# A two-layer attention and expert network: second-pair corners masked by VectorE, no shared exponentials in the causal layer, and sums joined by TensorE

## The diff under test

VectorE no longer makes exponentials in the causal layer, and there the second pair's values are multiplied in their own step (LATE 0). GpSimd clears the corners of the first pair only; VectorE clears those of the second by a product with a triangle of ones. After the first expert network TensorE sums x and the two expert outputs by products with the identity, and ScalarE copies the sums to x. The projection's bias is spread over the partitions once and added by GpSimd in the dense layer. ScalarE's queue writes and reads the rows of the first queries. The pass over row maxima is a loop of instructions, over operands of 128 rows with cleared spare rows, instead of unrolled code. In the dense layer the shared steps of three segments move, banks and the order of VectorE's work between the layers change, and several semaphores are shared by both layers.

```diff
-QK_BANKS = (2, 4, 6, 2)
+QK_BANKS = (2, 4, 2, 4)
-LATE = 3
+LATE = (0, 3)
...
-        if n:
-            take = t in ((2, 11, 14) if i == 0 and b > 0 else (2, 5, 8, 11, 14))
-        else:
-            take = b > 0 and t < TPB * b and t in ((), (3,) if i == 0 else (1, 3) if i == 3 else (3,),
-                                                  (4, 7) if i == 0 else (1, 4, 7),
-                                                  (4, 7, 10) if i == 0 else (1, 4, 7, 10))[b]
+        if n == 0 or st < 2 or st > len(STEPS[n]) - 8:
+            continue
+        if t in ((2, 5, 13) if i == 0 and b > 0 else (2, 5, 8, 11, 14)):
...
-    return 0 if n == 0 and SEGS[STEPS[n][st][0]][0] == 0 else min(LATE, (left + 1) // 2)
+    return min(LATE[n], (left + 1) // 2)
...
# GpSimd, corners, and the bias in place of its join
-                    for pr in range(2):
-                        corner = probs[pr][:, st % (RING0, RING1)[pr], :, 0:P]
-                        pool.wait_ge(attn[0]["ex"], 2 * st + pr + 1)
+                    corner = probs[0][:, st % RING0, :, 0:P]
+                    pool.wait_ge(attn[0]["ex"], 2 * st + 1)
...
-            def join_sums():
-                for g in range(NBLK):
-                    ts = slice(TPB * g, TPB * (g + 1))
-                    pool.wait_ge(choices_in[g], 32)
-                    pool.tensor_tensor(chosen[0][:, ts, :], chosen[0][:, ts, :], chosen[1][:, ts, :], ALU.add).then_inc(s_half, 1)
-                    pool.wait_ge(s_half, g + 1)
-                    pool.tensor_tensor(x[:, ts, :], x[:, ts, :], chosen[0][:, ts, :], ALU.add).then_inc(s_sum, 1)
+            def add_bias():
+                for b in range(NBLK):
+                    ts = slice(TPB * b, TPB * (b + 1))
+                    pool.wait_ge(s_z[2], b + 1)
+                    pool.wait_ge(attn[1]["ex"], 20 + 24 * b)
+                    pool.tensor_tensor(x[:, ts, :], x[:, ts, :],
+                                       bias[:, :].rearrange("p (o d) -> p o d", o=1).broadcast_to([P, TPB, D]),
+                                       ALU.add).then_inc(s_biased, 1)
# ScalarE
+            def copy_joined(g):
+                act.wait_ge(s_join, g + 1)
+                act.copy(x[:, TPB * g:TPB * (g + 1), :], ps[:, 6 + g % 2, :].rearrange("p (t d) -> p t d", d=D)).then_inc(s_xc, 1)
...
+            for k, ready in enumerate((s_head, s_mid, s_low)):
+                act.wait_ge(ready[0], 1)
+                act.dma_start(*rows_of_part(0, 0, 0, k)).then_inc(rows_w[0][0], 16)
+            act.wait_ge(rows_w[0][0], 3 * 16)
+            for j in range(2):
+                act.dma_start(*query_rows(0, 0, 0, j)).then_inc(q_in[0], 16)
# VectorE
+                def clear_second_pair(st):
+                    corner = probs[1][:, st % RING1, :, 0:P]
+                    dve.wait_ge(c_tri, 2)
+                    dve.wait_ge(s["ex"], 2 * st + 2)
+                    dve.tensor_tensor(corner, corner, triangle[:, :].rearrange("p (o n) -> p o n", o=1).broadcast_to([P, 2, P]),
+                                      ALU.mult).then_inc(s_masked[1], 1)
+
                 for p in range(NS + LOGITS_AT[n] + 1):
+                    if n == 0 and p < NS and STEPS[0][p][1] >= TPB * SEGS[STEPS[0][p][0]][0]:
+                        clear_second_pair(p)
...
-            for g in range(NBLK):
-                dve.wait_ge(s_sum, g + 1)
-                statistics(g)
-                if g % 2 == 1:
-                    deviations(g - 1, g + 1)
-                    normalised(2, g - 1)
-                    normalised(2, g)
-                    if g == 1:
-                        remainders(0)
-                        block_reach(0)
-                        low_parts(0)
+            for g in (0, 2):
+                for h in range(g, g + 2):
+                    dve.wait_ge(s_xc, h + 1)
+                    statistics(h)
+                deviations(g, g + 2)
+                if g:
+                    remainders(0)
+                normalised(2, g)
+                if g:
+                    low_parts(0)
+                normalised(2, g + 1)
             remainders(1)
+            block_reach(0)
+            low_parts(1)
             block_reach(1)
-            low_parts(1)
+            remainders(2)
             block_reach(2)
             score_bound()
-            remainders(2)
# TensorE
+                def join(g):
+
+                    pe.wait_ge(choices_in[g], 32)
+                    if g >= 2:
+                        pe.wait_ge(s_xc, g - 1)
+                    ts = slice(TPB * g, TPB * (g + 1))
+                    for k, src in enumerate((x, chosen[0], chosen[1])):
+                        ins = pe.matmul(ps[:, 6 + g % 2, :], ident[:, :], src[:, ts, :], start=k == 0, stop=k == 2)
+                    ins.then_inc(s_join, 1)
+
+                for g in range(NBLK - 1):
+                    join(g)
...
                     transposes(2, g, 0)
+                    if g == 0:
+                        join(NBLK - 1)
...
-                        for t in range(TILES):
...
+                        with pe.Fori(0, TILES) as t:
+                            pe.wait_ge(g_mx, 1 + (i * HG + h) * TILES + t)
                             for c in range(NBLK):
-                                ins = pe.matmul(ps[:, c, :],
-                                                qa[rows, 4 * (i % 2) + t // TPB, h // 2, P * (t % TPB):P * (t % TPB + 1)],
-                                                ka[rows, i, h // 2, BLK * c:BLK * (c + 1)], start=True, stop=True)
+                                ins = pe.matmul(ps[:, c, :], q_flat[:, bass.ds(t * P + N_TOK * (h % 2), P)],
+                                                ka[:, i, h // 2, BLK * c:BLK * (c + 1)], start=True, stop=True)
...
-                        pe.matmul(dst, attT[:, P * j:P * (j + 1)], wproj[:, :], start=True, stop=False)
-                        ins = pe.matmul(dst, ones_row[:, :], bproj[:, :], start=False, stop=True)
+                        ins = pe.matmul(dst, attT[:, P * j:P * (j + 1)], wproj[:, :], start=True, stop=True)
```

More of the change, by code:

```diff
@@ L108, in late @@
     left = len(STEPS[n]) - 1 - st
-    return 0 if n == 0 and SEGS[STEPS[n][st][0]][0] == 0 else min(LATE, (left + 1) // 2)
+    return min(LATE[n], (left + 1) // 2)
 def late_at(n, p):
-    return [st for st in range(max(0, p - LATE), min(p + 1, len(STEPS[n]))) if st + late(n, st) == p]
+    return [st for st in range(max(0, p - LATE[n]), min(p + 1, len(STEPS[n]))) if st + late(n, st) == p]
 def seg_done(n, q):
@@ L149, in hybrid_kernel @@
         bproj = sb("bproj", [1, D])
+        bias = sb("bias", [P, D])
         rw = sb("rw", [EXPERTS, D])
@@ L163, in hybrid_kernel @@
         qa = sb("qa", [P, Q_RING, 2, BLK], BF16)
+        q_flat = qa[:, :, :, :].rearrange("r a p n -> r (a p n)")
         vs = sb("vs", [P, TILES, V_COLS])
@@ L180, in heads_of_parts @@
             return ring_parts[g][:, 0:4:3, :]
+        triangle = sb("triangle", [P, P])
         highest_in = sb("highest_in", [P, 2, NBLK])
@@ L268, in hybrid_kernel @@
         c_route = sem("routing_constants_made")
+        c_tri = sem("triangle_made")
         c_vs, s_ident = sem("values_cleared"), sem("identity_made")
@@ L279, in hybrid_kernel @@
         ones_in = sem("ones_rows_in")
[L280 to L284, removed]
+        attn = [dict(sc=sem(f"{n}_scores"), ex=sem(f"{n}_exps"), v0=sem(f"{n}_values_first_pair"),
+                     v1=sem(f"{n}_values_second_pair")) for n in "ab"]
+        for k, v in dict(cl="score_taken", ch="exp_chain", dx="vector_exps", ev="acc_copied", tr="acc_transposed", nm="normalised",
+                         rc="reciprocal", on="quotient", lc="logits_copied", lg="logits").items():
+            attn[0][k] = attn[1][k] = sem(v)
         s_staged = sem("values_staged")
@@ L292, in hybrid_kernel @@
         s_warm = sem("table_warm")
+        s_bb, s_bbc, s_biased = sem("bias_spread"), sem("bias_copied"), sem("bias_added")
+        s_join, s_xc = sem("block_joined"), sem("x_copied")
         s_rt, s_rtc = sem("router_transposed"), sem("router_copied")
@@ L307, in hybrid_kernel, with rows_of_part, query_rows @@
         block = ctx.enter_context(nc.Block())
+        def rows_of_part(n, g, side, k):
+            cols = slice(BLK * g, BLK * (g + 1))
+            dst = rows_dram[side].rearrange("h (d t) n -> (h d) t n", t=TERMS)
+            at = [t for t in range(TERMS) if (Q_PARTS, K_PARTS)[side][t] == k]
+            step = at[1] - at[0] if len(at) > 1 else 1
+            src = part(n, g, side, k).rearrange("p (o n) -> p o n", o=1)
+            return dst[:, at[0]:at[-1] + 1:step, cols], src.broadcast_to([P, len(at), BLK])
+        def query_rows(i, b, at, j):
+            return (qa[HALF * j:HALF * j + ROWS, at, :, :], rows_by_half[0, i, j, :, :, BLK * b:BLK * (b + 1)])
         @block.sync
@@ L320, in write_rows @@
             def write_rows(n, g, side):
-                cols = slice(BLK * g, BLK * (g + 1))
-                parts = (Q_PARTS, K_PARTS)[side]
```

(81 more changed lines are left out.)

46 lines of the change are left out of this document (20 added, 26 removed).

## The program it belongs to

```python
x = x + causal_attention(layernorm(x))        # q = k = v = layernorm(x), 16 heads of 8, 2048 tokens
x = x + experts(layernorm(x))                 # 8 experts, top 2, FF 512, weights summed per token
x = x + dense_attention(layernorm(x))         # q, k, v = x @ w_qkv; no mask; then out @ w_proj + b_proj
x = x + experts(layernorm(x))
```

## The kernel as it stood

| what | value |
| --- | --- |
| time, median of 3 runs | 1157.85 us (1156.4 to 1160.3) |
| the profiled execution | 1156.26 us, span 1154.5 us |
| TensorE (PE) busy | 979.4 us, 85% |
| ScalarE (ACT) busy | 805.6 us, 70% |
| VectorE (DVE) busy | 773.6 us, 67% |
| GpSimd (POOL) busy | 234.3 us, 20% |
| causal attention, first exponential to last steps | 21.9 to about 313 us |
| first scores of the dense attention | 529.17 us |
| GpSimd's join of two blocks (L581, L583, in the chain) | 474.0 to 479.2 us, four adds of 1.26 to 1.27 us |

### One profiled run, no edit

One profiled execution on the slowest core, in us unless ns is written; L12 is line 12 of the kernel. 1 busy time (PEld: TensorE's weight loads), 2 busy tenths in 40 slices (PEclk: granted clock), 3 DMA queues, 4 the chain that ended last, 5 costly groups with the idle time before them and its releaser, 6 DMA issues.

```text
span 1154.5 us, 19807 instructions
## 1 busy us (share of the span) xinstructions
PE 979.4 (85%) x6805; PEld 395.9 (34%) x6805; DVE 773.6 (67%) x1843; ACT 805.6 (70%) x1015; POOL 234.3 (20%) x323
## 2 busy tenths in 40 slices
PE   3989899899829999256999999999999999549993
PEld 1222222222218888131222222222222222338882
DVE  7366687667574545456888588868885886455553
ACT  2968699799703444037999899989998999114441
POOL 2423113011105666400000000000000000016662
PEclk9989899999958999577999999999999999659997
DMA  7567000000011111359000000000000000011114
GB/s 197 136 213 179 1 1 1 1 2 1 1 42 35 48 49 47 85 163 223 8 9 9 8 9 9 8 9 1 1 1 2 1 2 1 0 52 47 47 47 130
DMA packets 57013, 52.66 MB, mean 46 GB/s; under 512 B 6667, under 2 KB 52340, under 8 KB 56916
## 3 DMA queue, kind: packets, MB, share of 16 engines
q1 hardware_dynamic: 51872, 40.85, 13.2%
q0 software_dynamic: 5056, 10.70, 3.1%
HBM read 30.15 MB, written 21.18 MB: 44 GB/s over the span
## 4 chain that ended last, share of the span: by engine, by line
PE 60%; DVE 18%; ACT 9%; issue 5%; DMA 5%; POOL 2%; SPq 0%; POOLq 0%; DVEq 0%; ACTq 0%
PE ps L1229 24%; PE ps L1199 16%; ACT ring L629 9%; PE ps L1332 9%; PE ps L1340 4%; DMA ring<-token_rows,row_in 2%; DVE temps L831 2%; DMA choice_rows<-ring,row_out 1%; PE ps L1237 1%; DVE temps L840 1%; DVE temps L847 1%; DVE ring L865 1%; DVE temps L851 1%; PE ps L1126 1%; POOL ring L551 1%
## 5 line engine op out<-in xcount | busy, mean ns | idle before, releaser
L629 ACT ACTIVATE ring<-ps 128x1024 f32<-128x1024 f32 (+3 forms) x832 | 688.1, 1041 | 70.3 <-PE ps L1199 69.7
L1229 PE MATMUL ps<-ring,vs 128*32 128x512 f32 (+3 forms) x3328 | 454.2, 590 | 0.8 <-DVE ring L865 0.8
L1199 PE MATMUL ps<-qa,ka 51*128 51x512 bf16 (+4 forms) x1664 | 282.5, 379 | 37.8 <-DVE temps L831 12.8
L1199 PEld LDWEIGHTS ps<-qa,ka 51*128 51x128 bf16 (+1 forms) x1664 | 70.9, 93 | 442.8 <-ACT ring L629 394.6
L551 POOL DMA_INDIRECT ring<-token_rows,row_in x80 | 77.4, 968 | 630.1 <-DVE row_in L988 572.7
L642 ACT ACTIVATE ring<-ps 128x256 f32<-128x256 f32 (+1 forms) x114 | 51.8, 455 | 132.6 <-PE ps L1332 132.1
L831 DVE TENSOR_SCALAR temps<-ps 128x512 f32<-128x512 f32 x102 | 70.0, 687 | 87.7 <-PE ps L1199 87.4
L1229 PEld LDWEIGHTS ps<-ring,vs 128*32 128x32 f32 x3328 | 69.5, 109 | 128.8 <-issue 111.5
L485 POOL TENSOR_SCALAR_AFFINE_SELECT ring<-ring 128x256 f32<-128x256 f32 x128 | 62.8, 501 | 225.8 <-ACT ring L629 224.4
L1332 PE MATMUL ps<-ring,wg 128*128 128x256 f32 x304 | 93.8, 391 | 1.2 <-DVE ring L1017 1.2
L1332 PE MATMUL ps<-ring,wu 128*128 128x256 f32 x304 | 92.6, 387 | 0.0
(11 more groups left out here) (168 smaller groups left out, 622.9 us busy)
## 6 DMA issues: line engine op xcount, KB each, us to landing
qa<-score_rows SPq DMA_DIRECT2D x64, 96.0 KB
ka<-score_rows SPq DMA_DIRECT2D x16, 288.0 KB, 4.9
ring<-choice_rows SPq DMA_DIRECT2D x16, 256.0 KB, 4.8
score_rows<-zT SPq DMA_DIRECT2D x8, 384.0 KB, 3.0
score_rows<-ring SPq DMA_DIRECT2D x6, 384.0 KB, 3.7
token_rows<-zx SPq DMA_DIRECT2D x8, 272.0 KB, 3.6
score_rows<-zT SPq DMA_DIRECT2D x8, 256.0 KB, 3.2
wg<-in_L_ffn_w_gate_dram SPq DMA_DIRECT2D x8, 256.0 KB, 6.4
```

Of the source, the lines that this page charges most:

```text
L629: act.activation(probs[pr][:, st % depth, 0:heads, 0:w], ps[:, 2 * slot:2 * slot + heads, 0:w], ACT.Exp, scale=SCALE).then_inc(s["ex"], 1)
L1199: ins = pe.matmul(ps[:, 2 * slot + jj, 0:w], ka[rows, i, pr, P * t:P * (t + 1)], qa[rows, q % Q_RING, pr, BLK - w:BLK], start=True, stop=True)
L1229: ins = pe.matmul(ps[32 * h:32 * (h + 1), 6 + q % 2, BLK - w:BLK], vs[:, t, c0:c0 + 32], probs[pr][:, st % (RING0, RING1)[pr], j, 0:w], st ...
```

## Measured

The edit saved 2.5% of the run time.

The changed kernel takes 1129.99 us (median of 4 runs, 1126.17 to 1130.72) against 1157.37 us before (median of 4). The ratio is 0.9753, with a 95% interval of 0.9724 to 0.9781: 27 us less.

The account below looks back on a forecast made before the run. ScalarE was taken to bound the causal part's full steps. From 1157.85 us, 11 (causal), 5 (between the layers) and 2 (dense bias products) came off, giving about 1140 us, range 1124 to 1156.

Parts of the forecast that it names:

- The main cause: Causal layer: without VectorE's eight-pass exponentials, ScalarE's 42 us idle time falls to 13 + 18, about 11 us less.
- 13 us more work: Causal layer: ScalarE gets back 31 exponentials, each costing the wide-narrow difference of 0.43 us, or 13 us.
- The cost of the masks: Causal layer: with LATE 0, second-pair values wait for a mask, 1.5 us in each of 12 later segments, 18 us.
- the 42 us that were read as ScalarE's idle time: Causal part, 45.8 to 315 us: ScalarE busy 227.1 of 269.2 us, idle 42 us, much of it from VectorE's queued passes.
- Waits behind a layernorm in the first block: Causal layer, first block: VectorE's masks queue behind its layernorm, costing some 3 us.
- the earlier query rows: Start of the kernel: a saving that the first block's mask waits of some 3 us eat up.
- The bias: Dense part: 16 bias products go, 2 us less.
- Between the layers: After the first expert network: join costs against gains from clock, shorter chain and issue gap, 5 us less in sum.
- TensorE's join: After the first expert network: 12 products of 512 columns, first two blocks ready some 4 us later than by GpSimd.
- the last join: After the first expert network: TensorE's last join adds 2 us.
- a full clock and a shorter chain: Between the layers: first q and k products at full clock, 2 us back; second statistics and deviations off the chain, 6 us.
- The gap behind the flag: Before the dense scores: issue gap of 5.02 us, read as the jump over the unrolled pass, should fall by 3 us.

## Looking back

### Why the prediction was right, and where it was not

The kernel was forecast at 1140 us, 18 us faster, and took 1130 us, 27 us faster. That is the right way and inside the range, but by a sum with one term much too small and others that do not stand as they were argued; where their totals agree with the measurement, some of it is luck.

**The main cause held.** The measured gain comes first of all from taking VectorE's eight-pass exponentials, and the late values that went with them, out of the causal layer. The forecast was that ScalarE would get 13 us more work and lose more than that in waits. With GpSimd clearing both corners, the kernel with these exponentials and late values put back took 1138.6 us and the one without them 1116.8 us, 21.8 us apart, and the first gather for the experts moved by 20.2 us. ScalarE's waits for scores in this layer were 45.1 us with them and 16.9 us without. The two parts were not tried apart. The added work was 9.9 us and not 13: the forecast took the mean duration of one exponential (1.080 us for 1024 columns, 0.654 us for 512), but successive ones overlap. In the trace of the kernel before, 188 of the wide ones keep ScalarE busy for 181.6 us and 56 of the narrow ones for 35.6 us, which is 0.97 and 0.64 us each, and 31 times the difference is 10 us.

**The cost of the masks was put in the wrong place.** They were priced at 1.5 us in each of twelve later segments, 18 us, and in the first block at 3 us. The forecast and the measured net for the layer agree (11 us forecast, 10.7 us measured to the first gather), but the parts don't, so the agreement is luck. Of the 42 us that were read as ScalarE's idle time, 4.4 us even lie behind the layer's last exponential, which ended at 310.6 us, and could not be gained. From 90 to 290 us ScalarE is busy 194.5 of 200 us, and 194.4 us when GpSimd clears both corners, so a mask of 0.43 us costs nothing there. The cost in this layer lies in the first 90 us, where VectorE's masks stand in its queue behind layernorms: there ScalarE is busy 52.2 us of 68.2 us, and 60.6 us when GpSimd does both. Put back to GpSimd, the second pair's masks made the kernel about 10 us faster (ratio 0.9664 against 0.9753). So the masks by VectorE are a loss inside a gain. Waits behind a layernorm in the first block had been forecast, as a small item that the earlier query rows would pay for. The first scores came at 21.85 us instead of 21.28 us, so those rows paid for nothing.

**The bias was the mis-sized term.** Its 16 products were put at 2 us and measured about 9 us (ratio 0.9833 with them back, 0.9753 without; the stretch from the first to the last added projection 338.3 against 327.8 us). The forecast had 0.125 us for each. A projection with them takes TensorE 3.3 us instead of 1.1 us: each bias product takes 0.42 us, and the projection's own products beside them take 0.42 us instead of 0.27 us. TensorE and ScalarE are both full there (busy 96% and 97% from 504 to 962 us), with three score slots between them, and the longer detour outlasts the slots: ScalarE waited 2.6 and 3.2 us at the first two projections with the bias products, and 0.39 us at the first without, and from 530 to 950 us its waits for scores were 14.2 us instead of 4.7 us. Three of the four projections lie in the stretch, so the detours are 6.6 us of its 10.5 us. Most of the rest goes with the clock: behind the second projection the granted clock was 0.50 from 754 to 760 us, and ScalarE waited 2.3 us more there, and the last projection took 4.5 us, with the products at its end 0.7 us apart. The kernel before had such falls too, to 0.83 in windows of 10 us behind its first and third projection; the changed kernel had 1.00 behind its first three. The mis-sized bias term is most of the difference between 1140 and 1130 us.

On what such a small product costs, the Trainium skill, "TensorE: Matmul & The Clock Gate", section "LDWEIGHTS (loading the stationary operand)", says that the time of a weight load follows the columns and not the rows. The traces agree: the bias product's load of 1 row by 128 columns takes 184 ns (median), the projection's load of 128 rows by 128 columns 192 ns.

**Between the layers the sum came out near, by terms that missed both ways.** It was forecast at 5 us less, and measured 16.0 us less up to the dense scores, of which 7.7 us are given back before the first projection is added, although that projection is itself 2.2 us shorter without the bias products. TensorE's join was forecast to be 4 us later than GpSimd's for two blocks, and the last join to add 2 us; measured 3.9 us (12.9 against 9.0 us after the first load) and 2.6 us. The work from the second block's join to the flag, which decides on the pass over row maxima, was forecast 6 us shorter (8 us by a full clock and a shorter chain, less the 2 us of the last join) and was 14.1 us shorter (28.3 against 42.4 us), partly because three of VectorE's small operations, 1.1 to 1.2 us each beside GpSimd's additions, take 0.17 us without them. The gap behind the flag was read as the jump over unrolled code and forecast to shrink by 3 us; it shrank by 5.8 us, from 7.6 to 1.8 us. The reading is borne out as far as that the gap hangs on the unrolled code: with it unrolled again the gap was 7.2 us. But its removal gained no time, since that kernel's ratio was 0.9751 against 0.9753. ScalarE's exponentials of the dense layer's first steps go to the room from which q and k rows are still being written to memory. The changed kernel waits 6.9 us for those writes; the unrolled one waits 0.5 us. Joined by GpSimd in the otherwise changed kernel, the ratio was 0.9777 (0.9760 to 0.9793), not to be told from the changed kernel's. The order of VectorE's work was not tried alone; that it makes most of what is left is argued from the traces.

On VectorE's slow operations, the Trainium skill, "GPSIMD Engine Reference", section 1, Specifications, states that GpSimd shares its SBUF interfaces with VectorE and that they contend when VectorE runs a 2-port mode or reads two SBUF inputs. The traces agree in part: the same operation took 1.16 us beside GpSimd's additions and 0.17 us without. One of the three slow operations reads two inputs and the other two read one; that those ran in a 2-port mode no trace here shows.

**The moved steps** of the dense layer, in which VectorE makes one head's exponential, had no term. With the old steps put back the stretch of the projections took 326.1 us instead of 327.8 us and the kernel had a ratio of 0.9712 (0.9694 to 0.9729), so they didn't gain.

### What to carry to other kernels

Before work goes to an engine with idle time, look at what stands in its in-order queue ahead of it: a mask of 0.43 us was free for 200 us, and behind layernorms such masks cost 8 us in the first 90. Where two engines are both full, price a detour of one from its measured duration (3.3 us and not 1.1 us for a projection with the bias), and expect to pay most of it once it outlasts the buffers between them. Price an engine's added work by busy time per instruction and not by mean duration, where successive instructions overlap (0.97 against 1.08 us). When a gap is removed in front of a transfer, find the next wait before counting the gain.

### What the runs showed of the hardware

- With a large block of code that is not taken, unrolled, between the flag and TensorE's next product, that product came 7.2 us after the flag; with the block as a loop it came 1.8 us after. VectorE's next operation came 0.08 us after the flag in both.
- A product with one row of weights is no cheaper than one with 128: its weight load takes 184 ns against 192 ns, it holds TensorE for 0.42 us with its neighbours slowed from 0.27 to 0.42 us, and without the 16 of them the kernel is 9 us faster.
- Three of VectorE's small operations (128x8) that start inside one of GpSimd's 128x512 additions end 0.01 to 0.03 us after it, 1.1 to 1.2 us long instead of 0.17 us. This is so in the kernel before too. VectorE's 128x128 statistics beside the same additions take their usual 0.87 us for four.
- The granted clock fell to 0.67 in a window in which TensorE was never idle by the profile (10.00 of 10 us busy), from the end of the eight small products of a projection with its bias on. It did so behind some of these projections and not others (0.83 behind the first and third of the kernel before, 1.00 behind its second). The changed kernel had 1.00 from 740 to 850 us.
